# Two layers of attention and experts on one core: GpSimd's share of the sums, a tail by token halves, weight loads without waits between them

## What was changed

In layer 0, GpSimd adds all four heads in units 1 to 4 of the first five blocks and VectorE adds one head in the later units; before, VectorE had one head in every unit. In the last block the last two units' exps go straight into the sums on TensorE. VectorE copies the maxima rows of heads 2 and 3 in layer 0 instead of ScalarE, and takes the reciprocals from PSUM. The first four token tiles are projected inside the last block, their residuals and statistics come before the last reciprocals, and the transposes of both halves come before the logits. GpSimd issues the loads of the first four experts one after the other and waits for all of them after the scatters; a counter `w_ready` then replaces the count of the DMAs, and the loop over the later experts is unrolled. Between the layers, the zeros of `QB` are written by ScalarE instead of DMAs, the fixed rows and the mask have a semaphore of their own or come later, and queries and keys are placed by halves, so that 12 of the first 16 maxima need only the first.

```diff
...
         PER_HALF = U[0] // HALF
+        POOL_ALL = 4
+        DIRECT = 2
         def adds_of(hb):
-            return PER_HALF - 1 if hb < BLOCKS - 1 else PER_HALF - 2
+            return PER_HALF - 1 if hb < BLOCKS - 1 else PER_HALF - 1 - DIRECT
         def adds_through(hb, v):
             return sum(adds_of(n) for n in range(hb)) + min(max(v, 1), adds_of(hb))
-        def dve_heads(hb):
-            return 1 if hb < BLOCKS - 1 else 2
+        def dve_adds_through(hb, v):
+            skipped = lambda n: POOL_ALL if n < BLOCKS - 1 else 0
+            return (sum(adds_of(n) - skipped(n) for n in range(hb))
+                    + max(min(max(v, 1), adds_of(hb)) - skipped(hb), 0))
+        def dve_heads(hb, v):
+            if hb == BLOCKS - 1:
+                return 2
+            return 0 if v <= POOL_ALL else 1
+        PROJ_V = [{5: (0, 1), 6: (2, 3)}, {4: (0, 1, 2, 3)}]
+        RESIDUAL_V = [{6: (0, 1), 7: (2, 3)}, {}]
+        RECIP_V = [6, 3]
+        RECIP_V_LAST = [2, 1]
+        NORM_V_LAST = 3
+        ROUTE_BANK = [6, 7]
+        PROJ_BANK = [[4, 5, 4, 5, 0, 1, 2, 3], [4, 5, 0, 1, 2, 3, 4, 5]]
...
+        EARLY_TILES = (NT // HALF - 1) * G
         def tile_of(hb, j):
+            if hb == BLOCKS:
+                return 0, j % G, j // G
             return hb // HALF % KC, j // (NT // HALF), hb % HALF * (NT // HALF) + j % (NT // HALF)
...
             sp.dma_start(Wqkv[1][:, :, :], w_qkv1.rearrange("(k p) n -> p k n", p=P)).then_inc(wq_in[1], 16)
-            place_same(KS[1][0][D:3 * D], key_rows[1], a_in[0])
-            place_same(QA[1][0][D:3 * D], mask_rows, a_in[0])
+            place_same(KS[1][0][D:3 * D], key_rows[1], fixed_in)
+            place_same(QA[1][0][D:3 * D], mask_rows, fixed_in)
             routed(0)
-            place_same(QB[1][0][2 * D:P], zero_rows, b_in[0])
-            place_same(QA[1][1][D:3 * D], mask_rows, a_in[1])
-            place_same(QB[1][1][2 * D:P], zero_rows, b_in[1])
...
-            sp.wait_ge(job_dve, job_number(1, "q", 0))
-            stack_direct(0)
+            for half in range(HALF):
+                cols = slice(half * BANK, (half + 1) * BANK)
+                done_a, done_b = (a_early, b_early) if half == 0 else (a_in[0], b_in[0])
+                sp.wait_ge(job_dve, JOBS[0] + JOBS[1] // HALF * half + 2)
+                for lo in (0, D * 3):
+                    for g in range(G):
+                        place(QA[1][0][lo:lo + D, g, cols], q_part(1, 0, False)[D * g:D * g + D, cols].bitcast(F32), done_a)
+                for g in range(G):
+                    place(QB[1][0][0:D, g, cols], q_part(1, 0, True)[D * g:D * g + D, cols].bitcast(F32), done_b)
...
+            place_same(QA[1][1][D:3 * D], mask_rows, a_in[1])
...
-                            pool.dma_start(dst[:, g, :].bitcast(F32), src[D * g:D * g + D].bitcast(F32)).then_inc(k_in[1], 16)
+                    for half in range(HALF):
+                        cols = slice(half * BANK, (half + 1) * BANK)
+                        pool.wait_ge(job_dve, JOBS[0] + JOBS[1] // HALF * half + 1)
+                        for dst, src in ((KS[1][0][0:D], k_part(1, 0, False)), (KS[1][0][3 * D:P], k_part(1, 0, True))):
+                            for g in range(G):
+                                pool.dma_start(dst[:, g, cols].bitcast(F32),
+                                               src[D * g:D * g + D, cols].bitcast(F32)).then_inc(k_in[1] if half else k_early, 16)
...
-                    c, u, first = hb // HALF, hb % HALF * PER_HALF + v, dve_heads(hb)
+                    c, u, first = hb // HALF, hb % HALF * PER_HALF + v, dve_heads(hb, v)
...
                     if layer == 0:
                         for v in range(PER_HALF):
                             accumulate(hb, v)
-                    if hb > BLOCKS * layer:
+                            if hb == BLOCKS - 1 and v == NORM_V_LAST:
+                                normalise(hb - 1, 1)
+                    if hb > BLOCKS * layer and hb != BLOCKS - 1:
                         normalise(hb - 1, 1)
...
+                def arrived(q):
+                    count = q if layer else q - m.slots
+                    if count:
+                        pool.wait_ge(w_in, W_BEFORE[layer] + count * W_LOAD[layer])
+                        pool.sem_inc(w_ready, 1)
                 early = 1 if layer else m.slots
                 for q in range(early):
-                    if q:
-                        pool.wait_ge(w_in, W_BEFORE[layer] + q * W_LOAD[layer])
-                    expert(q, q)
+                    expert(q, q, w_in if layer else w_first)
...
                 for q in range(early, m.slots):
-                    pool.wait_ge(w_in, W_BEFORE[layer] + q * W_LOAD[layer])
+                    arrived(q)
                     pool.wait_ge(shared_psum, HALF * m.IC)
-                    expert(q, q)
+                    expert(q, q, w_in)
+                if layer == 0:
+                    pool.wait_ge(w_first, m.slots * W_LOAD[0])
+                    pool.sem_inc(w_ready, m.slots)
                 pool.wait_ge(tables_ready, layer + 1)
-                with pool.Fori(m.slots, E) as q:
-                    done = pool.value_load(end_i[layer][0:1, bass.ds(q, 1)], min_val=1, max_val=m.blocks)
-                    pool.wait_ge(w_in, (q * W_LOAD[layer] + W_BEFORE[layer]))
+                for q in range(m.slots, E):
+                    done = pool.value_load(end_i[layer][0:1, q:q + 1], min_val=1, max_val=m.blocks)
+                    arrived(q)
                     pool.wait_ge(y_dve, done + m.blocks_before)
-                    expert(q, q % m.slots)
+                    pool.sem_inc(slot_free, 1)
+                    expert(q, q % m.slots, w_in)
+                arrived(E)
...
             for layer in range(2):
+                if layer:
+                    act.wait_ge(y_dve, ROUTED_BLOCKS)
+                    for low in QB[1]:
+                        act.activation(low[2 * D:P, :, :].rearrange("p g t -> p (g t)"),
+                                       ones[2 * D:P, 0:1].broadcast_to([2 * D, G * T]), ACT.Copy, scale=0.0)
...
-                def copy_rows(c, half, pair):
+                def copy_rows(c, half, heads):
                     hb = BLOCKS * layer + HALF * c + half
-                    if pair == 0:
-                        act.wait_ge(nmax_psum, hb + 1)
+                    act.wait_ge(nmax_psum, 2 * hb + 1 + heads[0] // 2)
+                    if hb == BLOCKS:
+                        act.wait_ge(b_early, 16 * G)
+                    else:
                         act.wait_ge(b_in[c % 2], placed(B_DMAS, layer, c))
                     rows = 1 if layer == 0 else D
-                    for g in (2 * pair, 2 * pair + 1):
+                    for g in heads:
                         last = act.activation(QB[layer][c % 2][D:D + rows, g, half * BANK:(half + 1) * BANK],
                                               PS[D * g:D * g + rows, 4, :], ACT.Copy)
-                    last.then_inc(nmax_act, 1)
+                    last.then_inc(nmax_act if heads[0] == 0 else nmax_late, 1)
...
+                            if next_rows and (pair == 0 or layer):
+                                copy_rows(c + half, 1 - half, (2 * pair, 2 * pair + 1))
...
-                        if v == SUMS_AT[layer] and (c or half):
+                        if layer and v == 0 and (c or half):
                             copy_sums(hb - 1)
-                copy_sums(BLOCKS * (layer + 1) - 1)
+                root(2 * layer + 1, 0)
+                if layer:
+                    copy_sums(BLOCKS * (layer + 1) - 1)
                 copy_weighted(BLOCKS * (layer + 1) - 1)
...
                 def reciprocals(hb, cuts):
-                    dve.wait_ge(sums_copied, hb + 1)
                     n, sums = BANK // cuts, norm_buffers(hb)[0]
+                    if layer == 0:
+                        dve.wait_ge(sums_psum, hb + 1)
+                        if hb >= 2:
+                            dve.wait_ge(normalised, normalised_before(hb - 1))
+                    else:
+                        dve.wait_ge(sums_copied, hb - BLOCKS + 1)
                     for i in range(cuts):
-                        dve.reciprocal(sums[:, i * n:(i + 1) * n], sums[:, i * n:(i + 1) * n]).then_inc(inverted, 1)
+                        src = PS[:, 7, i * n:(i + 1) * n] if layer == 0 else sums[:, i * n:(i + 1) * n]
+                        dve.reciprocal(sums[:, i * n:(i + 1) * n], src).then_inc(inverted, 1)
...
+                def copy_rows(hb):
+                    c = hb // HALF % KC
+                    dve.wait_ge(nmax_psum, 2 * hb + 2)
+                    dve.wait_ge(b_in[c % 2], placed(B_DMAS, 0, c))
+                    for g in range(2, G):
+                        last = dve.tensor_copy(QB[0][c % 2][D:D + 1, g, hb % HALF * BANK:(hb % HALF + 1) * BANK],
+                                               PS[D * g:D * g + 1, 4, :])
+                    last.then_inc(nmax_late, 1)
```

(167 more changed lines are left out.)

114 lines of the change are left out of this document (59 added, 55 removed).

## The computation

```python
def reference(x, ...):                      # x: 1 x 32 x 32 x 384, float32
    x = x + L0_conv(_ln_c(x))               # 12 heads of 32: softmax(q k / sqrt(32) + rel_h + rel_w) v over 1024 tokens, projection
    t = _to_tokens(x)
    t = t + L0_ffn(_ln_t(t))                # top 2 of 8 experts (inner 384): clamped gate * sigmoid, up + 1, down
    x = _from_tokens(t, x)
    x = x + L1_conv(_ln_c(x))               # attention in a 7 x 7 window, 12 query heads, 4 key and value heads, projection
    t = _to_tokens(x)
    t = t + L1_ffn(_ln_t(t))                # a shared expert and the top 2 of 8 experts (inner 768), silu
    return _from_tokens(t, x)
```

## Where the time went without the edit

| what | value |
|---|---|
| median of three runs | 1142.8 us |
| the profiled execution's own time | 1143.17 us |
| its span | 1141.6 us |
| TensorE busy | 1011.7 us (89%) |
| VectorE busy | 510.3 us (45%) |
| ScalarE busy | 321.9 us (28%) |
| GpSimd busy | 323.9 us (28%) |

### Profiler output for the unedited kernel

How to read it: one execution, slowest core, us unless ns; L and a number is a source line. 1 busy time by engine, 2 the same in 40 slices (tenths; PEclk the granted TensorE clock), 3 DMA queues, 4 the chain that set the end, 5 groups by cost and what they waited for, 6 DMA issues and landing times.

```text
span 1141.6 us, 13662 instructions
## 1 busy us (share of the span) xinstructions
PE 1011.7 (89%) x4561; PEld 587.9 (51%) x4562; DVE 510.3 (45%) x898; ACT 321.9 (28%) x492; POOL 323.9 (28%) x281
## 2 busy tenths in 40 slices
PE   6999999999980799997278888979999999999998
PEld 3755555554440466664136656558554554455554
DVE  4566687888562255553534465671111111111114
ACT  3514544554611122121014545241111111111100
POOL 5514677777735001000510000254000000000004
PEclk9999999999995799999598999999999999999999
DMA  8599308000077236411733100523344424411005
GB/s 293 148 284 279 85 14 172 1 1 1 2 269 260 70 138 221 152 55 50 206 96 73 43 15 2 193 78 118 131 152 160 158 81 175 175 51 42 14 27 159
DMA packets 47114, 132.45 MB, mean 116 GB/s; under 512 B 6865, under 2 KB 25817, under 8 KB 46808
## 3 DMA queue, kind: packets, MB, share of 16 engines
q1 hardware_dynamic: 32424, 67.41, 20.4%
q0 software_dynamic: 14640, 64.36, 15.8%
HBM read 89.88 MB, written 30.87 MB: 106 GB/s over the span
## 4 chain that ended last, share of the span: by engine, by line
PE 71%; DVE 9%; DMA 8%; ACT 5%; issue 4%; POOL 3%; SPq 1%; POOLq 0%; DVEq 0%; ACTq 0%
PE PS L1667 21%; PE PS L1688 10%; PE PS L1471 6%; PE PS L1520 5%; PE PS L1397 5%; PE PS L1640 4%; DMA Wd<-in_Wd_r 4%; PE PS L1501 3%; DVE nmax_part L1156 3%; PE PS L1503 3%; PE PS L1714 3%; ACT QB L946 2%; DMA bd<-in_bd 2%; PE PS L1451 2%; DVE exp_acc L1188 2%
## 5 line engine op out<-in xcount | busy, mean ns | idle before, releaser
L1667 PE MATMUL PS<-Wgu,xbT 128*128 x690 | 285.5, 556 | 9.2 <-DMA Wd<-in_Wd_r 5.4
L1667 PEld LDWEIGHTS PS<-Wgu,xbT 128*128 128x128 f32 x690 | 127.9, 191 | 127.6 <-issue 114.8
L962 ACT ACTIVATE expS<-PS 128x1024 f32<-128x1024 f32 (+3 forms) x156 | 135.5, 878 | 135.2 <-PE PS L1503 134.0
L1688 PE MATMUL PS<-Wd,hidT 128*128 x414 | 143.1, 491 | 1.5 <-DVE hidT L1297 0.8
L798 POOL TENSOR_TENSOR exp_acc<-exp_acc,expS 128x512 f32<-128x512 f32 (+1 forms) x65 | 124.5, 1915 | 47.6 <-ACT expS L962 46.8
L1471 PE MATMUL PS<-KS,QA 128*128 128x512 f32 (+2 forms) x288 | 109.3, 426 | 18.7 <-DVE nmax L1156 6.8
L1501 PE MATMUL PS<-QA,KS 128*128 128x512 f32 (+3 forms) x312 | 116.9, 380 | 9.0 <-ACT QB L946 9.0
L1156 DVE TENSOR_REDUCE nmax_part<-PS 128x1 f32<-128x512 f32 x160 | 103.6, 684 | 46.0 <-PE PS L1471 45.2
L1503 PE MATMUL PS<-QB,KS 128*128 128x512 f32 (+3 forms) x312 | 111.7, 364 | 0.0
L1688 PEld LDWEIGHTS PS<-Wd,hidT 128*128 128x128 f32 x414 | 78.7, 191 | 57.6 <-issue 14.4
L1471 PEld LDWEIGHTS PS<-KS,QA 128*128 128x128 f32 x288 | 52.2, 191 | 83.1 <-DVE nmax_part L1156 44.6
(11 more groups left out here) (170 smaller groups left out, 1177.2 us busy)
## 6 DMA issues: line engine op xcount, KB each, us to landing
Wgu<-in_Wgu POOLq DMA_DIRECT2D x8, 1152.0 KB, 6.3
Wgu<-in_Wg_r POOLq DMA_DIRECT2D x8, 1152.0 KB, 6.4
Wgu<-in_Wu_r POOLq DMA_DIRECT2D x8, 1152.0 KB, 8.5
Wd<-in_Wd_r POOLq DMA_DIRECT2D x8, 1152.0 KB, 10.8
xb<-block_rows_in SPq DMA_DIRECT2D x46, 192.0 KB, 2.4
block_rows_out<-yb SPq DMA_DIRECT2D x46, 192.0 KB, 1.9
part_rows<-parts SPq DMA_DIRECT2D x2, 3072.0 KB, 17.9
Wd<-in_Wd POOLq DMA_DIRECT2D x8, 576.0 KB, 7.1
```

The costliest lines, as they stand in the source:

```text
L962: act.activation(exp_tile(layer, c, unit)[:, pair, :].rearrange("p (b n) -> p b n", b=2)[:, :, lo:hi], PS[:, 2 * pair:2 * pair + 2, lo:hi] ...
L1667: last = pe.matmul(PS[:, 3 * par + lo // BANK, 0:n], xbT[:, par, kc, :], Wgu[layer][:, bass.ds(s, 1), kc, lo:lo + n], start=kc == 0, stop= ...
L1688: last = pe.matmul(PS[:, 7, 0:C], hidT[layer][:, par, i, :], Wd[layer][:, bass.ds(s, 1), i, :], start=i == 0, stop=i == m.IC - 1)
```

## On the chip

New time over old: 0.990, so faster.

| | kernel before | changed kernel |
|---|---|---|
| median | 1143.27 us (6 runs, 1140.9 to 1148.52) | 1132.86 us (6 runs, 1129.87 to 1136.2) |
| ratio to before | | 0.990, 95% interval 0.9874 to 0.9926 |
| profiled execution: own time, span | 1143.17 us, 1141.6 us | 1135.68 us, 1133.9 us |

The account below looks back on a forecast made before the run. The prediction took TensorE, busy 38.3 of 40 us, to bound layer 0's attention loop. It summed 8 + 9 + 4 + 3 = 24 us to 1119 us, 1103 to 1131 us in 8 of 10 cases.

Parts of the forecast that it names:

- The end of layer 0: End of layer 0's attention: row numbers at about 344.5 us instead of 352.0, scatters starting there and not at 353.0: 8 us.
- between the layers: From layer 0's end to layer 1's first maxima: 5 us from the fills of zeros and 4 us more, 9 us.
- four projections move ahead of the reciprocals: Layer 0's attention end: with residuals and half the statistics moved too, logits on VectorE at about 335.5 us instead of 343.3.
- GpSimd's waits for one expert after another: Layer 0's end: without these waits for weights, scatters start with the row numbers, not at 353.0 us; part of the 8 us.
- the router end: End of layer 1's attention: about 3 us gained, with reciprocals behind four residuals taking part of it back.
- The zeros written by ScalarE: Between the layers: fills of zeros leave the DMA queues, where the first gathered tile came only at 550.1 us; 5 us.
- The placing by halves: Between the layers: first maxima wait for the last evacuated projection, 593.8 us before, not QA's rows, 598.1 us; 4 us.
- the split copies of the maxima rows: Layer 0's attention: sharing these copies between ScalarE and VectorE may save 1 to 2 us, within 4 us in all.
- earlier release of the first pair of heads in layer 1: Layer 1's attention: releasing these heads early may save another 2 us, within 4 us in all.
- the adds: Layer 0's attention loop: what GpSimd takes from VectorE can give back little, as TensorE is busy 38.3 of 40 us.
- The strongest case against: First units of five blocks: GpSimd falls behind, holds the exps' buffers, costs over 30 us: 1150 us; slower had chance 0.03.

## Looking back

### Why the prediction was wrong: two ends of attention gave nothing or less

The direction was right, and the size was less than half of the forecast: 10.4 us (1143.27 to 1132.86, ratio 0.990, interval 0.9874 to 0.9926) where 24 us were expected. The main cause is the new order at the ends of the two attentions. The end of layer 0 gave 0.6 us instead of the 8 forecast, and that of layer 1 cost 7.1 us instead of giving 3, so 17.5 us are missing there; 5.5 us more than forecast between the layers hid a part of that. With both orders put back and the rest of the change kept, the kernel took 1123.45 us, 19.7 us under the kernel before.

**Layer 0's end: TensorE was taken to be free where it was full.** The prediction said that four projections move ahead of the reciprocals and that the logits come 8 us earlier; it charged nothing for the projections in their new place, though it counted TensorE busy for 38.3 of 40 us in that loop. That step failed. The projections of two tiles take 4.14 us in the changed kernel, and they were put into a block in which TensorE had nothing to spare. Between 290 and 310 us it was busy for 19.88 of 20 us before; the windows view of the changed kernel shows 20.00 of 20, two of the projections among them:

```profile
290.00:310.00 20.00, 20.00 (x102) 10.49 (x101) 11.66 (x9) 9.72 (x10) 16.64 (x6) 1.00 0.00 0
```

So the four tiles put 8.3 us of work ahead of the last sums. In the kernel before they ran while VectorE took the last reciprocals; in the changed kernel TensorE waits 1.47 us there. Moving work into a full loop hid it nowhere: the reciprocals began 6.8 us later, at 320.2 us instead of 313.4, the way from there to the row numbers became 6.8 us shorter, 31.8 us instead of 38.6, and the row numbers came at 352.05 us instead of 352.04. With the four projections behind the sums again, the reciprocals began at 312.0 us and the kernel took 1130.07 us; the stretch up to the row numbers was 2 to 5 us shorter in the traces, though the time alone can't tell it from 1132.86. So of the 8 us forecast, some 3 were to be had by the order that was tried instead: 106.1 us for that stretch against 109.5 in the kernel before.

**The waits for weights held next to nothing before, and would have held the changed kernel.** The prediction counted GpSimd's waits for one expert after another among the 8 us. In the kernel before the last of these waits ended at 350.1 us and the row numbers came at 352.0. With only these waits taken out of the kernel before, the first scatter began 0.5 us behind the row numbers instead of 1.0, and it took 1141.34 us, ratio 0.9992 (0.9975 to 1.0008). In the changed kernel the loads begin 6.8 us later, at 324.1 us, because they stand behind the later reciprocals. With the waits put back into it, the first scatter began 8.9 us behind the row numbers and the time was 1142.75 us, 9.9 us more than without them. This part of the change repaired what another part would have broken, and as a gain over the kernel before it is nothing that the time can tell.

**Layer 1's end: the price of the new order was named, and its sign missed.** The prediction said that the router end gives 3 us and that the reciprocals behind four residuals take part of it back. That step failed too: it took more than all. VectorE's order puts four residuals and the variances first, and each residual waits for its projection, 2 us apart; ScalarE's square root, which waits for the variances, stands ahead of the copy of the sums. The reciprocals begin at 716.9 us, 10.6 us after the first projection, against 0.8 us before. TensorE waits 4.16 us for the fifth projection, and runs the last four in 10.67 us where the first four took 8.01. The windows of these two stretches show why the last four are slower (the value before the DMA share is the granted clock):

```profile
706.30:718.40 12.10, 8.02 (x28) 4.48 (x24) 6.53 (x15) 1.18 (x3) 0.42 (x1) 0.94 0.00 1
718.40:729.20 10.80, 10.72 (x26) 6.09 (x27) 7.12 (x15) 0.00 (x0) 6.22 (x10) 0.75 0.62 232
```

The stretch from the first projection to the shared expert grew from 28.9 to 36.0 us. With the reciprocals and the copies of the sums put first again it was 27.3 us, 1.6 us better than before, and the kernel took 1126.04 us, ratio 0.9834 (0.9805 to 0.9864). So the gain of the router end was there, half of the 3 us forecast, and the order of the reciprocals cost 8.7 us in the trace.

**Between the layers the mechanism was right and the size too small.** The forecast was 9 us, and the two profiles show 14.5. The zeros written by ScalarE gave 6.1 us, against 5 forecast: with them and a mask brought by DMAs again, VectorE waited 11.3 us instead of 6.5 for the first gathered tile, and the kernel took 1139.0 us. The placing by halves gave 5.3 us, against 4: with the first maxima waiting for both halves, the kernel took 1138.12 us. What the prediction left out is the clock. Behind a wait of 4.95 us the granted clock was 0.74, in the changed kernel, with a wait of 1.82 us, it was 1.00, and the start of layer 1's attention, from its first maxima to its first weighted sums, took 3.4 us less. The Trainium skill, in "TensorE: Matmul & The Clock Gate", section "What's actually happening", says that the throttled state is the default and that activity releases it; the traces agree, with 0.75 behind the wait of 4.16 us and 0.74 behind that of 4.95 us. This part of the gain is not sure, though: of seven traces with the short wait, five kept the full clock and took 15.1 us for that stretch, and two fell to a mean of 0.80 and took 18.2 us.

**GpSimd's share and the early release of heads.** The prediction gave 4 us to the split copies of the maxima rows and to an earlier release of the first pair of heads in layer 1, and little to the adds. The loop of layer 0 gained 2.2 us, of which the adds are about 0.8: with GpSimd's share as before that loop took 147.4 us instead of 146.6, and the kernel 1134.19 us. What gave the rest was not tried by itself. The attention of layer 1 from its first weighted sums to its first projection took 104.9 us before and 104.8 after, so the 2 us forecast there are 0.1. What releases its blocks was not tried. The strongest case against, that GpSimd falls behind, didn't come: one add of two heads took 2.46 us after and 2.43 before, in the same stretch of the loop.

Added up from the traces: -2.2 in layer 0's loop, -0.6 at its end, -14.5 between the layers and at the start of layer 1, -0.1 in its attention, +7.1 at its end. That is -10.3 us, beside the 10.4 us by which the medians differ. That they agree to 0.1 us is chance: traces of one and the same code differ by 3 us in the end of layer 0 and at the start of layer 1's attention.

TensorE's waits in the changed kernel (us in all, times, longest) name what is left, and the third row, a wait of 1.47 us in layer 0 and one of 4.16 in layer 1, stands where the order was changed:

```profile
PE PS L1533 <- DVE Xn L1178: 29.8, 6, 18.3
PE PS L1806 <- DMA xb<-block_rows_in: 29.2, 1, 29.2
...
PE PS L1693 <- POOL XnT L855: 5.6, 2, 4.2
```

The 29.2 us for the first block's rows are nearly what they were, 29.8: sixteen scatters, 1.27 us apart, begin when the row numbers are there, and nothing in the change shortens that.

### What to carry to other kernels

Before work is moved ahead of a late result, look whether the engine is idle where it goes: four projections moved into a loop in which TensorE was busy 20.00 of 20 us came back one for one. On an engine that takes its work in order, put what others wait for first; four residuals and a root ahead of the reciprocals cost 6.8 us. A wait that ends 2 us before the next input is worth next to nothing until something ahead of it moves, so test such a part both alone and beside the rest: 1.9 us, within the noise, in the one and 9.9 us in the other.

### What the runs showed of the hardware

A wait on TensorE can be paid twice. After 4.16 us without work, projections that took 8.01 us took 10.67, and in six traces with that wait 10.63 to 10.78; after 4.95 us, a stretch that took 15.1 us took 18.5. A short wait can do the same in one execution and not in the next: behind 1.82 to 1.85 us that stretch took 15.1 us in five traces and 18.2 in two.

Small VectorE operations on two tensors stretched beside GpSimd's. In the changed kernel:

```profile
742.77 9.07 POOL L903 TENSOR_TENSOR gu_lo<-shared_gu,gu_hi 128x768 fp32r<-128x768 f32 x5 [6.05 <-ACT gu_hi L1086]
...
744.77 3.57 DVE L1347 TENSOR_TENSOR chosen<-iota_e,top_f 128x64 f32<-128x64 f32 x2
...
748.38 1.76 DVE L1351 TENSOR_TENSOR picked<-chosen 128x64 f32<-128x64 f32 x1
```

Two comparisons that took 0.36 us in the kernel before, at a time when GpSimd was between two subtractions, took 3.57 us, and the sum behind them 1.76 us instead of 0.23. Each is near one of GpSimd's subtractions, 1.81 us (9.07 us for five). The Trainium skill, in "SBUF — State Buffer", section "Terms", says that VectorE and GpSimd share a pair of ports, held for a whole instruction while the other is blocked; the trace agrees, with 1.76 to 1.79 us for an operation that takes 0.18 to 0.23 alone. In the kernel before, the same befell another small operation, the difference of the top values (`gap`): 1.47 us beside a subtraction, 0.42 us in the changed kernel. No run here tried it by itself, and what it costs stays open: VectorE's first product for the shared expert stands behind these operations, and TensorE waited 3.9 us for it, 4.1 us before.
